# The loops over batch groups in the eight-expert self-attention and in the first attention written out

### What does this kernel compute?

```python
    def _L0_xattn_ref(query, key_value, Wq, bq, Wk, bk, Wv, bv, Wo, bo):
        ...
        attn = jnp.einsum('bhqd,bhkd->bhqk', q, k) * scale
        attn = jnp.clip(attn, -CLAMP, CLAMP)
        attn = jax.nn.softmax(attn, axis=-1)
        ...
        x = jnp.einsum('bhqk,bhkd->bqhd', attn, v).reshape(B, Nq, Cq)
        return x @ Wo + bo

    def _L0_ffn_ref(x, rW1, rb1, ln_g, ln_b, rW2, rb2, qW, qb, kW, kb, vW, vb, oW, ob):
        ...
        gates = jnp.moveaxis(expert_mask, -1, 0)

        def expert_step(acc, params):
            qw, qb_, kw, kb_, vw, vb_, ow, ob_, g = params
            q = (x @ qw.T + qb_).reshape(B, S, H, Dh).transpose(0, 2, 1, 3)
            k = (x @ kw.T + kb_).reshape(B, S, H, Dh).transpose(0, 2, 1, 3)
            v = (x @ vw.T + vb_).reshape(B, S, H, Dh).transpose(0, 2, 1, 3)
            scores = jnp.einsum('bhqd,bhkd->bhqk', q, k) * scale
            p = jax.nn.softmax(scores, axis=-1)
            o = jnp.einsum('bhqk,bhkd->bhqd', p, v)
            o = o.transpose(0, 2, 1, 3).reshape(B, S, E) @ ow.T + ob_
            return (acc + o * g[..., None], None)
```

### What does the change do?

`groups`, inside `head_attention`, is called by GpSimd, TensorE, ScalarE and VectorE with their own `body`. It now calls the body for all `NI` groups in a Python loop, with the group's number a constant: `NI` is 16 in the eight-expert stage and 8 in the first attention. The work of a body is as it was.

```diff
         def groups(eng, body):
-            body(0, True, False)
-            with eng.Fori(1, NI - 1) as g:
-                body(g, False, False)
-            body(NI - 1, False, True)
+            for g in range(NI):
+                body(g, g == 0, g == NI - 1)
```

### What does the profiler show before the change?

How to read it: one execution, slowest core, us unless ns; L and a number is a source line. 1 busy time by engine, 2 the same in 40 slices (tenths; PEclk the granted TensorE clock), 3 DMA queues, 4 the chain that set the end, 5 groups by cost and what they waited for, 6 DMA issues and landing times. The chain is left out here.

```text
span 7936.9 us, 190772 instructions
## 1 busy us (share of the span) xinstructions
PE 6381.9 (80%) x72740; PEld 4307.4 (54%) x72740; DVE 5526.4 (70%) x13171; ACT 3648.7 (46%) x7456; POOL 1873.0 (24%) x3796
## 2 busy tenths in 40 slices
PE   1886799999999999994333584989998789999692
PEld 0443465666566566662223452567776567777471
DVE  6777676776666677677999318967777768777742
ACT  1333355555555555553333232256666346666320
POOL 0220233333333333332111301000000454000146
PEclk9887899999999999996666696989999899999896
DMA  1000000000000000000000100000000321000132
GB/s 40 1 0 2 17 3 3 3 2 2 2 3 2 3 3 2 2 2 9 0 0 0 45 3 4 2 12 1 1 1 5 94 75 28 1 1 1 56 96 84
DMA packets 93070, 121.90 MB, mean 15 GB/s; under 512 B 16212, under 2 KB 61783, under 8 KB 91959
## 3 DMA queue, kind: packets, MB, share of 16 engines
q1 hardware_dynamic: 75030, 75.68, 3.0%
q0 software_dynamic: 17280, 35.42, 1.9%
HBM read 72.39 MB, written 38.80 MB: 14 GB/s over the span
## 5 line engine op out<-in xcount | busy, mean ns | idle before, releaser
L824 DVE TENSOR_REDUCE ga_max<-ps 128x8 f32<-128x1024 f32 (+1 forms) x1152 | 1348.4, 1212 | 285.6 <-PE ps L622 277.0
L767 ACT ACTIVATE nx_all<-ps 128x1024 f32<-128x1024 f32 (+1 forms) x1152 | 1123.2, 1021 | 612.5 <-PE ps L655 606.6
L843 DVE TENSOR_TENSOR ga_turned<-ps,cols 128x512 bf16<-128x512 bf16 x576 | 398.4, 692 | 606.5 <-PE ps L629 606.5
L622 PE MATMUL ps<-ga_k,nx_all 32*128 32x128 f32 (+1 forms) x18432 | 701.9, 290 | 69.3 <-issue 48.6
L622 PEld LDWEIGHTS ps<-ga_k,nx_all 32*128 32x128 f32 x18432 | 592.1, 193 | 165.0 <-issue 127.6
L644 PE MATMUL ps<-nx_all,ga_k 32*128 32x512 f32 (+1 forms) x4608 | 674.1, 655 | 3.9 <-DVE ga_max L824 3.0
L549 POOL TENSOR_TENSOR nx_all<-ga_q,cols 128x512 f32<-128x512 f32 x576 | 586.5, 1039 | 312.3 <-ACT ga_q L774 312.3
L761 ACT COPY ga_raw<-ps 128x256 f32<-128x256 f32 x576 | 214.3, 372 | 967.7 <-PE ps L684 963.7
L676 PE MATMUL ps<-nx_all,ga_v 128*18 128x128 f32 (+1 forms) x18432 | 645.2, 283 | 6.9 <-ACT nx_all L767 5.2
L1190 DVE TENSOR_REDUCE wa_sums<-wa_p 128x4 f32<-128x480 f32 x512 | 332.2, 649 | 353.0 <-ACT wa_p L1132 353.0
L1132 ACT ACTIVATE wa_p<-ps,wa_max 128x120 f32<-128x120 f32 x2048 | 546.0, 394 | 3.0 <-DVE wa_max L1182 2.9
(11 more groups left out here) (448 smaller groups left out, 13119.1 us busy)
## 6 DMA issues: line engine op xcount, KB each, us to landing
answered_in_order<-nx_all SPq DMA_DIRECT2D x39, 256.0 KB, 2.0
cv_h<-conv_rows SPq DMA_DIRECT2D x8, 1024.0 KB, 5.9
kept_rows<-nx_all SPq DMA_DIRECT2D x2, 4096.0 KB, 17.3
answered<-nx_all SPq DMA_DIRECT2D x32, 256.0 KB, 2.1
answered_early<-nx_all SPq DMA_DIRECT2D x28, 256.0 KB, 2.5
wa_w<-in_a_w SPq DMA_DIRECT2D x2, 2048.0 KB
nxT_all<-in_m_w SPq DMA_DIRECT2D x2, 2048.0 KB, 19.7
out<-x_all SPq DMA_DIRECT2D x8, 512.0 KB, 3.2
```

Source lines behind the costliest of these rows:

```text
L622: mm = pe.matmul(k.ps[:, SS + rg, j * nk:(j + 1) * nk], qm[rows, e % 2, j, t * P:(t + 1) * P], k_sb[rows, e % 2, t * nk:(t + 1) * nk], sta ...
L767: act.activation(pT[0:nk, s % 2, 8 * half:8 * half + 8, :].rearrange("p h n -> p (h n)"), k.ps[0:nk, at:at + 2, :].rearrange("p a n -> p ( ...
L824: dve.tensor_reduce(negmax[:, s % 2, 8 * half:8 * half + 8].rearrange("p (a h) -> p a h", a=2), k.ps[:, SS + 2 * half:SS + 2 * half + 2, 0 ...
L843: dve.tensor_tensor(turned[:, s % 2, :, :], bc(k.ps[:, SO, 256:320].bitcast(BF).unsqueeze(1), [P, 4, P]), bc(k.cols[:, 8:12].unsqueeze(2), ...
```

### How long did it take before?

| | |
|---|---|
| median of 3 runs | 7941.87 us (7928.03 to 7957.34) |
| profiled execution, own time | 7938.69 us |
| span of the profile | 7936.9 us |
| instructions | 190772 |
| TensorE matmul busy | 6381.9 us (80%) |
| VectorE busy | 5526.4 us (70%) |
| ScalarE busy | 3648.7 us (46%) |
| GpSimd busy | 1873.0 us (24%) |
| DMA queues of instructions | 9.16 MB and 1.64 MB |

### Did it help?

Change in run time: -1.3%.

The kernel takes 7846.26 us (median of 4 runs, 7835.66 to 7858.02) against 7949.60 us for the kernel before in the same series (7928.03 to 7959.57). The ratio is 0.9874, 95% interval 0.9845 to 0.9903: about 100 us, or 1.3%, faster. The profiled execution took 7836.12 us, with a span of 7834.3 us; before it was 7936.9 us.

A forecast was written before the change was run, and what follows sets the result against it. The prediction took TensorE to bound the eight-expert stage, busy for 2621 of 2730 us. From 7942 us it subtracted 75 us there and 2 us in the first attention, giving 7865 us, range 7835 to 7895 us.

The forecast's parts named there:

- The removed time lies on TensorE's own sequence: Eight-expert stage: the time removed is on TensorE's instruction sequence, which ends the stage, so all 75 us come off.
- The first term: Eight-expert stage: 13 looped periods, each about 5.8 us longer than a written-out one, give 75 us saved.
- The second term: First attention: TensorE's five jumps of a short body cost at most a few microseconds, entered as 2 us.
- The feared other side: Eight-expert stage: instruction fetch falls behind, three more 3.2 us gaps in each of 14 groups, about 8001 us; chance 0.03.

### Why was the prediction right, and what it had wrong?

The forecast was 7865 us, in a range of 7835 to 7895 us; 7846 us was measured. The gain was forecast at 77 us and measured at some 100 us; the time came out nearer than the gain, since the forecast started from 7942 us and the kernel before took 7950 us in the series of the change. Direction and cause were right, one step of the mechanism was incomplete, and the two terms of the sum were too small.

**The main cause.** Four engines looped over the groups of four batch elements. In the eight-expert stage their jump back from one round to the next, which they make at about the same place, cost about 5.6 us, 13 times; the looped body cost a further 0.7 us in each of 14 groups, together some 83 us. Written out, the stage fell from 2590.3 to 2508.4 us, 82 of the some 100 us; with this stage alone written out it fell to the same 2508.4 us and the kernel by 74 us. That it is the jump was shown by keeping the loops and putting two groups in a round: with 6 jumps instead of 13 the stage lost 30.7 us, and only the periods (from one group to the next) with a jump in them were long (174.8 against 167.9 us).

**What a jump consists of.** The forecast read the gap in TensorE's timeline as the refilling of the instruction stream with a fall of the clock behind it, and both were borne out. TensorE stood 3.1 to 3.7 us with nothing to wait for but its code: in each of the 13 gaps one packet of 16 KB of instructions was fetched, and the gap ended 1.6 to 1.7 us after it had landed. Behind the first of these gaps 1.2 us of work still ran at full clock, 2.4 GHz; then the granted clock was 0.52, nearly all at 1.2 GHz, and some four microseconds later it was full again. This slow stretch is the other two microseconds: the step behind the gap, from one burst of scores to the next, took 6.3 to 7.8 us, where it otherwise takes 5.1. The refill hangs on the length of the body: a group of the first attention has a quarter of the work, its code was fetched once (0.09 MB of instructions between 260 and 620 us), and its jumps cost TensorE 0.3 to 0.4 us; with two groups in a round 0.62 MB were fetched there and the jumps cost 4.06 and 3.48 us. The Trainium skill says in "Runtime: NRT & Kernel Launch", section "Instruction fetch mechanics", that a taken branch to code that is no longer held has to have its page fetched by DMA before execution goes on, and that this is one reason to unroll; the traces agree, with 3.3 us on average for such a jump of TensorE.

**"The removed time lies on TensorE's own sequence", so that it "comes off whole".** This step was incomplete. With TensorE alone written out the stage lost only 32.6 us of 82: VectorE has its jump at the same place of the round, stood 2.4 us there, and TensorE waited 2.1 us for the maximum of its scores, 13 times, in ten of them with slowed matmuls behind. With all engines but TensorE written out the stage lost 9 us and the kernel nothing (ratio 0.9999, 0.9976 to 1.0022). With TensorE and VectorE written out it was as short as with all four, 2509.7 us. The gap was shown at one engine but had two owners at the same time; the forecast came out, by luck in this step, because the change took away both.

**The first term, 75 us, was measured at 82 us.** It compared the looped periods with the ones at the two ends of the stage, 167.6 and 167.7 us. These still have the entry to the loop and the exit from it in them, and the second a looped body; wholly written out a period is 167.2 us, and there are 15 of them.

**The second term, "at most a few microseconds" for the first attention, was 24 us in the profiled pair.** It was right for the jumps, 1.8 us of idle in all. The rest goes with the clock: granted 0.94 instead of 0.90 from 220 to 640 us. How much of this belongs to the change is not settled: the executions of the changed kernel alone lie 22 us apart, those of the kernel before up to 40 us within a series. With that stage alone written out the kernel gained nothing (ratio 0.9995, 0.9982 to 1.0009) and the stage took 518 us at a clock of 0.89, in an execution 14 us above that kernel's median. On the other side the two kernels with everything, or with TensorE and VectorE, written out had 496 us there, and are 17 us faster by the median than the one with the eight-expert stage alone written out. Over eight profiled executions the stage took 496 to 518 us with TensorE written out and 520 to 534 us with TensorE looping. In this stage TensorE waits for VectorE's clipping of the scores twice per batch element, 60.5 us in all between 220 and 640 us in both kernels, and in both its clock falls and comes back several times. That written-out code makes those falls rarer is an inference from few executions.

**The feared other side did not appear.** Straight-line code did not starve TensorE: all 15 periods took 167.1 to 167.5 us, and no idle time of TensorE without a cause in the profile was longer than 0.3 us from 1000 to 3300 us. The code fetched was 10.87 MB against 10.80 MB: the eight-expert loop had fetched its body for each round anyway (that stage alone written out fetched 0.4 MB less than before), and the first attention alone written out fetched 0.5 MB more, without a gap of this kind on TensorE there either.

### What carries over to other kernels?

Look at the timeline of every engine where a hardware loop jumps back, and at the instruction queues: a body that was fetched again each round paid 3.1 to 4.1 us at TensorE's jump here and 2.4 to 2.6 us at VectorE's, mostly with a stretch of low clock behind it, while a body that stayed resident paid 0.3 to 0.4 us. A body of the first kind gains by being written out, or by fewer and longer rounds, and only in part by writing out the one engine that shows the gap (33 of 82 us here): the engines jump together, and the second one's jump stands behind the first one's. Where TensorE's clock goes up and down within a stage, judge a change of some 20 us by its timed runs and not by one pair of profiles.

### What did the runs show of the hardware that had not been expected?

- Two engines' jumps overlap in most part: TensorE's alone left 73 of 82 us in place, VectorE's (with ScalarE's and GpSimd's) 49 us. ScalarE's and GpSimd's jumps cost nothing that can be seen (2509.7 against 2508.4 us).
- TensorE's wait at a jump follows the fetch of its code: a 16 KB packet 0.5 to 1.0 us into the gap, 0.9 to 1.4 us long, and work 1.6 to 1.7 us after it has landed, in all 13 gaps.
- Doubling a loop's body made its jump dearer, 6.9 instead of 5.6 us of the period in the eight-expert stage.
- A gap of only 2.0 to 2.2 us (TensorE waiting for VectorE in its jump) also had slowed matmuls behind it, in ten of 13 cases.
- The same written-out code of the first attention took 518.2 us in one kernel's execution and 496.3 us in another's, at a granted clock of 0.89 and 0.94.
